# Random features of a head pair: one 128-row product, or two 64-row products

## The edit

The features of a head pair come from two products of 64 rows and 256 columns, each from its own half of the rows. The two heads' results go to different banks; a bank holds up to two node tiles, so a pair takes three steps (two, two and one tile) and six jobs instead of five. The key copies, query maxima, biases and exponentials follow that layout. The squares are taken one pair at a time while the key columns are made. The first value tile's product is issued after two pairs of key features. In the head loop the next pair's features are issued two steps after the attended product of an even head and one step in the odd head, and the order of transpositions and of VectorE's and ScalarE's work is changed to match; the key exponentials move one head later. In layer 0 the subtraction of the edge maximum and the exponential of it come two heads later.

```diff
+TILE_GROUPS = ((0, 2), (2, 4), (4, 5))
...
-                    def features(tag, x, hp, t):
-
-                        b = bank_for(RA, (tag, L, hp, t))
-                        pe.matmul(b[0:P, :], x[:, hp, t * P:(t + 1) * P], PROJ[:, L % 2, :, :].rearrange("p c m -> p (c m)"),
-                                  start=True, stop=True).then_inc(act_filled, 1)
+                    def features(tag, x, hp, g):
+
+                        two = [bank_for(RA, (tag, L, hp, g, e)) for e in range(2)]
+                        t0, t1 = TILE_GROUPS[g]
+                        for t in range(t0, t1):
+                            for e in range(2):
+                                r0, m0 = DH * e, NF * (t - t0)
+                                ins = pe.matmul(two[e][0:P, m0:m0 + NF], x[r0:r0 + DH, hp, t * P:(t + 1) * P],
+                                                PROJ[r0:r0 + DH, L % 2, e, :], start=True, stop=True)
+                                if t == t1 - 1:
+                                    ins.then_inc(act_filled, 1)
...
                     for hp in range(H // 2):
-                        for t in range(T):
-                            features("kd", KT, hp, t)
-
-                    wait(squares_ready, 2 * L + 2)
+                        if hp == 2:
+                            chunk_ready(c0 + 2)
+                            values(0)
+                        for g in range(3):
+                            features("kd", KT, hp, g)
+
+                    wait(squares_ready, 2 * KD * (L + 1))
...
-                    for t in range(T - 1):
-                        features("qd", QT, 0, t)
+                    for g in range(2):
+                        features("qd", QT, 0, g)
...
-                    chunk_ready(c0 + 2)
-                    values(0)
+                    values(1)
...
-                    values(1)
                     values(2)
-                    features("qd", QT, 0, T - 1)
+                    features("qd", QT, 0, 2)
...
-                        if h:
+                        if h % 2 == 0:
+                            if h:
+                                attended_turned(h - 1)
+                            context_turned(h)
+                            for i in range(3):
+                                queries_turned(h + 1, i)
+                            attend(h)
+                            if h + 2 < H:
+                                features("qd", QT, h // 2 + 1, 0)
+                                features("qd", QT, h // 2 + 1, 1)
+                        else:
+                            if h + 1 < H:
+                                features("qd", QT, h // 2 + 1, 2)
+                            context_turned(h)
                             attended_turned(h - 1)
-                        if h + 1 < H:
-                            queries_turned(h + 1, 0)
-                        context_turned(h)
-                        if h + 1 < H:
-                            queries_turned(h + 1, 1)
-                            queries_turned(h + 1, 2)
-                        attend(h)
-                        if h % 2 == 0 and h + 2 < H:
-                            for t in range(T):
-                                features("qd", QT, h // 2 + 1, t)
+                            attend(h)
+                            if h + 1 < H:
+                                for i in range(3):
+                                    queries_turned(h + 1, i)
...
+                    if L != GNN:
+                        wait(vec_drained, RV.count(("q", L, m, 1)))
+                        nc.scalar.activation(SQQ[:, m, :], QT[:, m, :], ACT.Square).then_inc(squares_ready, 1)
+                        if m:
+                            wait(act_drained, RA.count(("k", L, m - 1, 1)))
+                            nc.scalar.activation(SQK[:, m - 1, :], KT[:, m - 1, :], ACT.Square).then_inc(squares_ready, 1)
                 if L == GNN:
                     high_part(WPER * L + 3)
                 if L != GNN:
+                    wait(act_drained, RA.count(("k", L, KD - 1, 1)))
+                    nc.scalar.activation(SQK[:, KD - 1, :], KT[:, KD - 1, :], ACT.Square).then_inc(squares_ready, 1)
                     for hp in range(H // 2):
-                        for t in range(T):
-                            b = fill_of(("kd", L, hp, t))
-                            nc.scalar.copy(KP[:, 2 * hp:2 * hp + 2, t, :], b[0:P, :].rearrange("p (c m) -> p c m", c=2)).then_inc(act_drained, 1)
-                        if hp == 0:
-                            wait(act_drained, RA.count(("k", L, KD - 1, 1)))
-                            nc.scalar.activation(SQK, KT, ACT.Square).then_inc(squares_ready, 1)
-                        if hp == 1:
-                            wait(vec_drained, RV.count(("q", L, KD - 1, 1)))
-                            nc.scalar.activation(SQQ, QT, ACT.Square).then_inc(squares_ready, 1)
+                        for g, (t0, t1) in enumerate(TILE_GROUPS):
+                            for e in range(2):
+                                b = fill_of(("kd", L, hp, g, e))
+                                nc.scalar.copy(KP[:, 2 * hp + e, t0:t1, :], b[0:P, 0:(t1 - t0) * NF].rearrange("p (t m) -> p t m", m=NF))\
+                                    .then_inc(act_drained, 1)
 
...
-                    def q_exp(hp, tiles=range(T)):
+                    def q_exp(hp, g):
                         if hp:
 
                             wait(vec_filled, RV.count(("qt", L, 2 * hp - 1, 2)))
-                        for t in tiles:
-                            b = fill_of(("qd", L, hp, t))
-                            wait(qbias_ready, (H // 2 * L + hp) * T + t + 1)
-                            for c in range(2):
-                                ins = nc.scalar.activation(QP[:, c, t, :], b[0:P, c * NF:(c + 1) * NF],
-                                                           ACT.Exp, bias=NQ[:, 2 * hp + c, t:t + 1])
+                        t0, t1 = TILE_GROUPS[g]
+                        for e in range(2):
+                            b = fill_of(("qd", L, hp, g, e))
+                            wait(qbias_ready, (H // 2 * L + hp) * 3 + g + 1)
+                            for t in range(t0, t1):
+                                ins = nc.scalar.activation(QP[:, e, t, :], b[0:P, (t - t0) * NF:(t - t0 + 1) * NF],
+                                                           ACT.Exp, bias=NQ[:, 2 * hp + e, t:t + 1])
                             ins.then_inc(act_drained, 1)
...
-                    q_exp(0, range(T - 1))
+                    q_exp(0, 0)
+                    q_exp(0, 1)
                     k_exp(0)
-                    q_exp(0, range(T - 1, T))
-                    k_exp(1)
+                    q_exp(0, 2)
+                    for h in range(1, 4):
+                        k_exp(h)
                     for h in range(H):
                         for c in range(2):
                             n0, n1 = columns(c)
                             b = fill_of(("ocol", L, h, c))
                             nc.scalar.copy(OCOL[:, h % 2, n0:n1], b[0:DH + 1, 0:n1 - n0]).then_inc(act_drained, 1)
                         if h % 2 == 0 and h + 2 < H:
-                            q_exp(h // 2 + 1)
-                            k_exp(h + 2)
+                            for g in range(3):
+                                q_exp(h // 2 + 1, g)
+                        if h % 2 and h + 3 < H:
                             k_exp(h + 3)
+                            k_exp(h + 4)
                         if h == 1:
                             high_part(WPER * L + 5)
-                        if L == 0 and h == 3:
+                        if L == 0 and h == 5:
                             wait(edge_sub_ready, 1)
                             nc.scalar.activation(EA[:, :, :], EA[:, :, :], ACT.Exp).then_inc(edge_exp_ready, 1)
...
-                        wait(act_drained, RA.count(("kd", L, h // 2, T - 1)))
+                        if h == 4:
+                            take_v(0)
+                        wait(act_drained, RA.count(("kd", L, h // 2, 2, h % 2)))
                         V.tensor_reduce(KM[:, h:h + 1], KP[:, h, :, :], mybir.AxisListType.XY, ALU.max).then_inc(kmax_part, 1)
...
-                    def q_max(hp, tiles=range(T)):
-                        for t in tiles:
-                            job = ("qd", L, hp, t)
+                    def q_max(hp, g):
+                        t0, t1 = TILE_GROUPS[g]
+                        for e in range(2):
+                            job = ("qd", L, hp, g, e)
                             wait(act_filled, RA.count(job))
-                            then(V.tensor_reduce(QM[:, 2 * hp:2 * hp + 2, t], RA.bank(job)[0:P, :].rearrange("p (c m) -> p c m", c=2),
-                                                 AX_X, ALU.max))
-
-                            V.scalar_tensor_tensor(out=NQ[:, 2 * hp:2 * hp + 2, t], in0=QM[:, 2 * hp:2 * hp + 2, t], scalar=-1.0,
```

(93 more changed lines are left out.)

## The program it belongs to

```python
def softmax_kernel(data, proj, is_query, eps=0.0001):          # data: 8 heads x 625 nodes x 64, proj: 256 x 64
    normalizer = d ** (-0.25)
    data_dash = einsum('bhnd,md->bhnm', data * normalizer, proj)
    diag = sum(data ** 2, axis=-1, keepdims=True) * 0.5 * normalizer ** 2
    if is_query: m = max(data_dash, axis=-1, keepdims=True)
    else:        m = max(data_dash, axis=(-2, -1), keepdims=True)
    return ratio * (exp(data_dash - diag - m) + eps)
...
for i in range(2):                                             # the two mixing layers
    y = layernorm(x, ...); q, k, v = y @ Wq[i] + bq[i], y @ Wk[i] + bk[i], y @ Wv[i] + bv[i]
    qp, kp = softmax_kernel(q, proj[i], True), softmax_kernel(k, proj[i], False)
    k_sum = kp.sum(axis=2); d_inv = 1.0 / einsum('bhnm,bhm->bhn', qp, k_sum)
    ctx = einsum('bhnm,bhnd->bhmd', kp, v)
    o = einsum('bhmd,bhnm,bhn->bhnd', ctx, qp, d_inv)
    x = x + o @ Wo[i] + bo[i]
    y = layernorm(x, ...); x = x + gelu(y @ W1[i] + b1[i]) @ W2[i] + b2[i]
```

## Where the time went without the edit

| what | value |
|---|---|
| median of 3 executions | 1166.03 us (1165.9 to 1168.65) |
| profiled execution, device time | 1168.53 us |
| its span | 1166.7 us |
| PE busy | 1048.1 us (90%), 5833 instructions |
| DVE busy | 683.8 us (59%), 1286 instructions |
| ACT busy | 566.6 us (49%), 895 instructions |
| POOL busy | 284.0 us (24%), 237 instructions |

### Its profile

One profiled execution on the slowest core, in us unless ns is written; L12 is line 12 of the kernel. 1 busy time (PEld: TensorE's weight loads), 2 busy tenths in 40 slices (PEclk: granted clock), 3 DMA queues, 4 the chain that ended last, 5 costly groups with the idle time before them and its releaser, 6 DMA issues.

```text
span 1166.7 us, 15507 instructions
## 1 busy us (share of the span) xinstructions
PE 1048.1 (90%) x5833; PEld 764.3 (66%) x5833; DVE 683.8 (59%) x1286; ACT 566.6 (49%) x895; POOL 284.0 (24%) x237
## 2 busy tenths in 40 slices
PE   3899989799999999899999888879999888999894
PEld 2846557788877555589989666658998643444341
DVE  7755767866673568563445387758434662434344
ACT  2374544433344646263423599956332221766562
POOL 6103000045434555544410053320000050000004
PEclk9999999999999999999999989999999799999997
DMA  8996201133233121122227435132320775759935
GB/s 248 242 219 221 102 1 37 37 74 75 40 100 74 2 38 3 2 74 74 74 73 202 115 86 152 22 82 72 141 72 1 298 231 154 246 184 353 376 100 159
DMA packets 97480, 141.65 MB, mean 121 GB/s; under 512 B 47379, under 2 KB 47501, under 8 KB 96783
## 3 DMA queue, kind: packets, MB, share of 16 engines
q1 hardware_dynamic: 38798, 84.03, 21.1%
q0 software_dynamic: 49568, 40.52, 16.1%
q10 hardware_dynamic: 9042, 16.13, 4.4%
HBM read 111.57 MB, written 28.88 MB: 120 GB/s over the span
## 4 chain that ended last, share of the span: by engine, by line
PE 64%; DVE 13%; ACT 13%; issue 5%; DMA 2%; POOL 1%; SPq 1%; ACTq 1%; POOLq 0%; DVEq 0%
PE bank L487 18%; PE bank L758 14%; PE bank L476 5%; PE bank L858 5%; PE bank L555 4%; PE bank L579 3%; PE bank L561 2%; PE bank L872 2%; ACT EXPB L1277 2%; PE bank L785 2%; DMA EWS<-in_L_ffn_expert_w_dram 1%; PE bank L821 1%; ACT TRB L1290 1%; DVE st L1466 1%; DVE YLOW L1488 1%
## 5 line engine op out<-in xcount | busy, mean ns | idle before, releaser
L1038 POOL DMA_INDIRECT pair_table<-ATTRS,idx x80 | 172.4, 2155 | 299.8 <-DMA pair_table<-ATTRS,idx 186.6
L487 PE MATMUL bank<-YHIGH,WHIGH 128*128 128x314 f32 (+1 forms) x576 | 181.2, 315 | 13.0 <-DVE YLOW L1488 5.5
L487 PE MATMUL bank<-YLOW,WHIGH 128*128 128x314 f32 (+1 forms) x576 | 177.8, 309 | 0.0
L487 PE MATMUL bank<-YHIGH,WLOW 128*128 128x314 f32 (+1 forms) x576 | 177.7, 309 | 0.0
L487 PEld LDWEIGHTS bank<-YHIGH,WHIGH 128*128 128x128 f32 x576 | 110.4, 192 | 17.3 <-issue 11.0
L487 PEld LDWEIGHTS bank<-YLOW,WHIGH 128*128 128x128 f32 x576 | 110.3, 191 | 0.2
L487 PEld LDWEIGHTS bank<-YHIGH,WLOW 128*128 128x128 f32 x576 | 110.1, 191 | 0.0
L1314 ACT ACTIVATE ARENA<-bank,COLS 128x314 f32<-128x314 f32 (+1 forms) x96 | 49.7, 523 | 120.3 <-PE bank L487 120.3
L858 PE MATMUL bank<-EWS,ZB 128*64 x288 | 99.8, 490 | 2.1 <-ACT EW1B L1387 1.3
L758 PE MATMUL bank<-WHIGH,HTHIGH 128*125 128x512 f32 x240 | 96.0, 400 | 0.0
L758 PE MATMUL bank<-WLOW,HTHIGH 128*125 128x512 f32 x240 | 95.4, 397 | 0.0
(11 more groups left out here) (339 smaller groups left out, 2204.6 us busy)
## 6 DMA issues: line engine op xcount, KB each, us to landing
EWS<-in_L_ffn_expert_w_dram SPq DMA_DIRECT2D x16, 1536.0 KB, 13.2
W<-in_L_mix_W_dram SPq DMA_DIRECT2D x16, 1024.0 KB, 5.2
EWS<-in_L_ffn_expert_w_dram SPq DMA_DIRECT2D x16, 768.0 KB, 13.9
pair_table<-zero POOLq DMA_DIRECT2D x5, 2441.4 KB, 44.5
ARENA<-pair_table POOLq DMA_DIRECT2D x5, 2187.5 KB, 12.0
W<-in_L_gnn_W_dram SPq DMA_DIRECT2D x8, 1024.0 KB, 5.3
YT<-turn_rows ACTq DMA_DIRECT2D x34, 194.0 KB, 5.9
slot_in<-zero POOLq DMA_DIRECT2D x18, 256.0 KB, 6.8
```

The costliest lines, as they stand in the source:

```text
L487: ins = pe.matmul(b[:, 0:n], Wp[:, w, k, m * 128:(m + 1) * 128], X[:, k, n0:n0 + n], start=(k == 0 and i == 0), stop=(k == KD - 1 and i == 2))
L1038: pool.indirect_dma_start(out=pair_table[:, :], out_offset=bass.IndirectOffsetOnAxis(ap=idx[:, j:j + 1], axis=0), in_=VC[:, j, :], in_offs ...
```

## Forecast, written ahead of the run

TensorE was taken to bound all three stretches of a mixing layer, with ScalarE's copies then pacing the key features. Savings of 7.5, about 2.1 and 5 us made 14 us a layer, 28 for two: 1138 us, between 1131 and 1150.

## Measured

The kernel now needs 1.6% less time.

The kernel went from 1165.97 us (4 executions) to 1148.84 us (4 executions, 1143.89 to 1150.2), a recorded ratio of the fast runs of 0.9837 with a 95% interval of 0.9807 to 0.9867 (the two medians alone give 0.9853). The forecast was 1138 us, between 1131 and 1150.

What follows compares the result with a forecast made beforehand.

Steps and rivals of the forecast that it cites:

- The sum: Both mixing layers: 14 us saved in each, 28 us for two, giving 1138 us, between 1131 and 1150.
- all three terms: Savings per mixing layer: key features with value tile 7.5 us, first pair's query features about 2.1 us, head loop 5 us.
- The cost of a node tile: A pair's features: the two row halves overlap, so a tile takes about 0.43 us instead of 0.86.
- Key features: Key features plus value tile: ScalarE's copies set the pace, value tile fits TensorE's gaps; about 13 us, 7.5 us less.
- First query features and what follows: Values stretch: the first pair's query features give 2.1 us, less a little for a bank held until its exponentials.
- Head loop: Loop over heads: three pairs give up 2.15 us each, 6.4 us; VectorE does not bound but its order may cost; 5 us kept.
- the split order as a risk: Slower case, halves not overlapping: split loop order makes TensorE wait some 1 us a head pair; 1176 us, slower at 0.03.

## Afterwards

### Why the prediction held in sum, and where it was wrong

**The main cause: two products of 64 rows share TensorE.** In the two mixing layers TensorE had 26.7 us less work, and the layers became 18.4 us shorter. With full 128-row products in the otherwise unchanged new arrangement the kernel took 1170.52 us against 1148.84, so without this overlap nothing of the gain is left. The overlap does not carry it alone: with the short products and the old order of the head loop the kernel took 1167.56 us. The Trainium skill, "TensorE: Matmul & The Clock Gate", section "Part 3: Packing small matmuls — row/col tiling", says that products which need only part of the array's rows can run at the same time in it; by that rule the trace agrees, as four node tiles took 2.00 us in 64-row pairs, and 3.4 us as the 128-row products of the kernel before. The same skill's "TensorEngine Tiling (Array Packing)", section "Gotcha 1: PSUM Pressure", says that different row tiles write to different PSUM banks; the change gives each head a bank of its own, and no run here puts both into one.

**The sum.** The forecast was 14 us a layer, 28 in all and 1138 us. The layers gave 8.9 and 9.4 us, and the median fell by 17.1 us, just inside the stated range. The direction and the mechanism held; all three terms were mis-sized, and so was the cost of a node tile, which goes into each of them.

**The cost of a node tile: forecast 0.43 us, measured about 0.5.** The forecast took half of the old 0.86 us. The graph layer's records that it read did not say half: 1.33 us for what would take 2.1 us one after another is 0.63 of it, which gives 0.54 us a tile. In the changed kernel four tiles took 2.00 us; where a pair's twenty records ran in one piece, they took 2.65 us with the last one's tail, 0.53 us a tile:

```profile
67.13 2.65 PE L562 MATMUL bank<-PROJ,QK 64*125 64x256 f32 x20
```

So a pair gives up 1.6 us and not 2.15. (The line is of the edit that makes the value tile in four groups.)

**Key features: forecast 7.5 us, measured 4.5 us.** The stretch and the value tile had taken 17.92 + 2.78 = 20.70 us and took 16.24. The forecast let ScalarE's copies set the pace, with TensorE's 8.6 us of features and the value tile fitting into some 13 us. TensorE was busy for 13.69 us, more than the whole stretch was to last. And the tile did not fall into a gap: its products were issued in one piece of 2.97 us, while ScalarE, out of full banks, idled for 3.37 us. With the tile spread over the four pairs the stretch still took 15.2 us, TensorE being busy for 14.1 of them; the way to the first context was then 34.6 us instead of 35.6 in one arrangement of VectorE's drains and 35.9 in another. So it was TensorE's own work, and not the copies, that kept the stretch from 13 us. The forecast also left out VectorE: its eight key maxima of 1.44 us ended 19.6 us behind the first feature, 1.2 us before TensorE needed them, and where its drain of the value tile stood badly they held TensorE up. Of the squares the forecast put one ahead of the first copy; three stood there, 0.61 us each. Put back as two pieces of 2.2 us among the copies, they lengthen the stretch by 0.9 us: taking them out was worth little.

**First query features and what follows: forecast 2.1 us less a little, measured 2.9 us.** That is 25.05 − 2.78 = 22.27 us before against 19.38. TensorE's work fell by 1.7 us only. The rest is a wait of 1.15 us at the end of the stretch that the forecast had not counted:

```profile
103.33 2.34 PE L561 MATMUL bank<-ARENA,V 125*65 125x256 f32 x10 [1.15 <-DVE ARENA L1680]
```

In the kernel before, TensorE waited there for VectorE's last step on the first head's key features. The change puts that step ahead of the last value tile, and TensorE has no idle time left in the stretch. With 128-row products in the new arrangement the stretch took 21.10 us, so about 1.2 us of this term come from the order and not from the short products. This was luck for the sum.

**Head loop: forecast 5 us of 6.4, measured 1.6 us** (66.98 to 65.40; 1.7 in layer 1). TensorE's work fell by 4.8 us (62.49 to 57.73), not 6.4, and its idle time grew by 3.2 us (4.5 to 7.7), where the forecast allowed 1.4. The forecast argued that VectorE with 46 us of work in 61 does not bound. The share of busy time was no measure of that. In the new order the low part of the next weights, 2.20 us, stood between the copies of the turned queries and the copy of the context that TensorE needs next, and TensorE waited 4.5 us in the loop for that copy, where before it had waited 0.4. The order does this and not the shorter product: with 128-row products in the new order the wait was the same 4.5 us, and with short products in the old order it was 0.2 us. With the low part moved to a place where VectorE would otherwise wait for features, the loop fell to 61.97 us and the kernel to 1141.16 us. That this is the length the forecast had for the loop, 61.9 (66.98 − 5), is chance: there TensorE's work fell by 4.8 us and its idle time hardly changed (4.5 to 4.2).

**The new loop order was needed.** With the old order and the short products TensorE waited three times 2.5 us a layer for banks held until their exponentials, the clock fell behind some of these waits, and the kernel took 1167.56 us. The forecast's sum had the split order as a risk only; the runs show that all of the gain hangs on the new order as a whole. Which of its parts does it was not separated.

### What to carry to other kernels

Products over 64 rows can be issued in pairs from alternate halves, into different banks, instead of padding one product with zeros; here that made four node tiles cost 2.00 us instead of 3.4, so count on somewhat more than half. Such a gain in TensorE's work becomes time only if the loop is ordered so that banks come free and inputs come ready in time: with the old loop order nothing of it was left. When the order of a loop is changed, look at each in-order engine's line for work that belongs to none of this loop's steps: it can be harmless in one order and on the path in the next. A job "moved into a gap" fills it only if it is issued while the gap is there; check that the engine which is to set the pace still has full banks at that point, and sum the busy time of the others over the stretch too.

### What the runs showed of the hardware

The granted clock follows small changes of order. With the old loop order TensorE was busy for 2.00 of 4.48 us, then in the next 4.06 us the mean granted clock was 0.58, a mix of the 2.4 and the 1.2 GHz level, and the context's five products took 3.99 instead of 2.16 us; behind the first pair's equally long wait they took 2.30 us, at full clock. Also in the new order, with the value tile in four groups, one head's transpositions and attended product took 2.01 and 2.85 us, where the same work of the first head took 1.07 and 2.11 us. It stands behind the wait for the low part and made that loop 67.07 us long instead of 65.40 (the same work of the third pair of heads took 2.08 and 2.65 us when the value tile was also drained earlier, and that loop 67.0 us):

```profile
131.85 0.34 DVE YT L1723
...
132.58 2.01 PE bank L648 x10
134.59 2.85 PE bank L588 x8
```

With the low parts out of the way no such fall shows in either loop, and the four executions lay within 0.9 us, where those of the changed kernel spread over 6.3 us; the three other edits with four executions, which keep the low parts on the path, spread over 2.1 to 3.3 us. That such falls make the spread was not traced. The Trainium skill, "TensorE: Matmul & The Clock Gate", section "HAM oscillation — how this bites in real kernels", describes a kernel in which the waits between groups of matmuls bring the lower clock back each time; the falls here stand behind waits too, and the first pair's shows that an equal wait need not do it.

The untouched stretches behave alike. From 20 to 40 us, ahead of layer 0's features, the mean clock was 0.91 in the profiled execution of before and 1.00 in that of after:

```profile
20.00:40.00 20.00, 13.60 (x78) 13.40 (x79) 17.89 (x19) 8.69 (x14) 13.54 (x14) 1.00 1.03 241
```

In the changed kernel layer 0 began 1.5 us earlier than before; in four of the six edits, among them the fastest, it began where it had before. And in the graph layer the stretch of the attention's products took 97.5 us before (661.7 to 759.2) and 93.9 us after (639.8 to 733.7); beyond its first 20 us the clock was 0.88 to 0.95 in four of eight pieces of 10 us before, and 1.00 in all of them after. So the 6.3 us by which the two profiled spans differ outside the mixing layers are not put down to the change.
